# Moving one VectorE operation behind the product and the scan of its tick, in a fused convolution, state-space and attention kernel

## The edit

VectorE's multiply-add of tick 3 is issued after the product and the scan of tick 3 and no longer ahead of them. It keeps its two waits, its operands and its signal. The running maximum of the tick follows it, as the other small work does.

```diff
                         ev = sched.small_uses(T)
-                        c = sl - 1
-                        if sched.chunk(c) and r == 3:
-                            full_wait(dve, ("y", c))
-                            full_wait(dve, ("out", c - 1))
-                            nc.vector.scalar_tensor_tensor(out=ysb[:], in0=u[:, c % 2, :], scalar=dskip, in1=bank_of(("y", c))[:],
-                                                           op0=ALU.mult, op1=ALU.add).then_inc(S["dve_took"], 1)
                         if sched.scans(T):
                             wait(dve, f"lanes{T % SLOTS}", T, 16)
...
                             nc.vector.tensor_tensor_scan(
                                 hst[:, slot_of(T), :], dA[:, T % 2, :], DBU[:],
                                 carry[:, g:g + 1] if sl % CHUNKS else 0.0, ALU.mult, ALU.add).then_inc(S["scan"], 1)
+                        c = sl - 1
+                        if sched.chunk(c) and r == 3:
+                            full_wait(dve, ("y", c))
+                            full_wait(dve, ("out", c - 1))
+                            nc.vector.scalar_tensor_tensor(out=ysb[:], in0=u[:, c % 2, :], scalar=dskip, in1=bank_of(("y", c))[:],
+                                                           op0=ALU.mult, op1=ALU.add).then_inc(S["dve_took"], 1)
                         for e in ev:
                             if e[0] == "max":
                                 small_use(e)
```

## The program it belongs to

```python
y = leaky_relu(conv2d_3x3(x, conv_w1, conv_b1))
y = leaky_relu(conv2d_3x3(y, conv_w2, conv_b2))
seq = mamba(y.reshape(bN, cN, hN * wN).transpose(0, 2, 1), ...)
...
# inside mamba, for each position (d_t = delta, u_t = x, b_t, c_t from x):
h = jnp.exp(d_t[..., None] * A) * h + (d_t * u_t)[..., None] * b_t[:, None, :]
y = jnp.einsum('bdn,bn->bd', h, c_t)
...
y = (ys + x * D) * jax.nn.silu(z)
return y @ out_proj_w
...
# attention layer
attn_c = softmax(einsum('bcn,bdn->bcd', xc, xc))
attn_s = softmax(einsum('bcn,bcm->bnm', q, k))
return x + _conv1x1(w_bn, concatenate([attn_c @ x, v @ attn_s.T], axis=1))
```

## The kernel as it stood

| what | before |
|---|---|
| median of 3 runs | 8285.81 us (8284.54 to 8287.15) |
| profiled execution | 8273.81 us, span 8272.0 us |
| TensorE busy | 7526.8 us (91%), mean granted clock 0.95 |
| VectorE busy | 6384.9 us (77%) |
| ScalarE busy | 5779.3 us (70%) |
| GpSimd busy | 3397.1 us (41%) |
| DMA, share of 16 engines in the main queue | 76.2% |
| the multiply-add `ysb` | 128 times, 95.5 us busy, 390.6 us of VectorE idle before it, all for TensorE's `y` bank |

### Its profile

The page is one execution under the profiler, slowest core; times in us unless marked ns, Lnnn a source line. Parts: engine busy times, 40 slices in busy tenths (PEclk is TensorE's granted clock), DMA queues, the critical chain, the costliest instruction groups (busy, mean ns, idle before and its releaser), DMA issues. The chain is left out here.

```text
span 8272.0 us, 143757 instructions
## 1 busy us (share of the span) xinstructions
PE 7526.8 (91%) x44622; PEld 2839.9 (34%) x44622; DVE 6384.9 (77%) x10331; ACT 5779.3 (70%) x10216; POOL 3397.1 (41%) x4134
## 2 busy tenths in 40 slices
PE   9963489999999999999989999999999999999999
PEld 2321133333333333333333333333333333333333
DVE  2228888888888888888878888888888888888831
ACT  1124477777877778777777777777778777787765
POOL 0015544444444444444444444444444444444400
PEclk9986689999999999999999999999999999999999
DMA  9838878888787878787877888788787878888710
GB/s 152 134 91 218 222 198 203 208 201 207 196 209 202 200 201 205 203 207 200 204 187 201 206 204 208 195 205 207 200 206 195 209 200 202 204 201 203 184 36 12
DMA packets 856720, 1555.81 MB, mean 188 GB/s; under 512 B 401288, under 2 KB 419472, under 8 KB 855952
## 3 DMA queue, kind: packets, MB, share of 16 engines
q1 hardware_dynamic: 853904, 1546.08, 76.2%
q10 hardware_dynamic: 2048, 0.53, 0.0%
HBM read 1335.21 MB, written 193.74 MB: 185 GB/s over the span
## 5 line engine op out<-in xcount | busy, mean ns | idle before, releaser
L1264 POOL TENSOR_TENSOR hst<-hst,cbc 128x512 f32<-128x512 f32 x2048 | 2618.2, 1278 | 3575.8 <-DVE bank L1159 3553.5
L1170 DVE TENSOR_TENSOR_SCAN hst<-dA,carry,bank 128x512 f32<-128x512 f32 x1792 | 2294.2, 1280 | 142.6 <-issue 36.6
L1036 ACT ACTIVATE pr<-bank 128x512 f32<-128x512 f32 x4096 | 2224.3, 603 | 40.2 <-PE bank L936 38.8
L947 PE MATMUL bank<-pr,vt 128*32 128x512 f32 x16384 | 2244.9, 621 | 0.0
L868 PE MATMUL bank<-kx,qr 96*128 96x512 f32 x4096 | 2046.6, 501 | 201.3 <-DMA kx<-kx_d 90.8
L988 ACT ACTIVATE gains<-bank 128x512 f32<-128x512 f32 x2048 | 1222.3, 597 | 994.3 <-PE bank L868 702.3
L1042 ACT ACTIVATE dA<-lanes,small 128x512 f32<-128x512 f32 x2048 | 1502.5, 734 | 524.5 <-DMA lanes<-spread_d 492.6
L1159 DVE TENSOR_TENSOR bank<-lanes,bbc 128x512 f32<-128x512 f32 x2048 | 1517.7, 741 | 264.3 <-DMA lanes<-spread_d 237.9
L1113 DVE CUSTOM_DVE_ANT_0 gains<-bank,gains 128x512 f32<-128x512 f32 x2048 | 1371.0, 669 | 388.5 <-PE bank L868 382.2
L936 PE MATMUL bank<-qr,kr 98*128 98x512 f32 x4096 | 1392.4, 413 | 184.3 <-ACT pr L1036 164.2
L868 PEld LDWEIGHTS bank<-kx,qr 96*128 96x128 f32 x4096 | 782.0, 191 | 1597.4 <-issue 1003.9
(11 more groups left out here) (114 smaller groups left out, 5118.9 us busy)
## 6 DMA issues: line engine op xcount, KB each, us to landing
lanes<-spread_d SPq DMA_DIRECT2D x2048, 512.0 KB, 6.4
seqt<-seq_d SPq DMA_DIRECT2D x256, 128.5 KB, 4.9
spread_d<-dsp SPq DMA_DIRECT2D x128, 256.0 KB, 2.0
spread_d<-usp SPq DMA_DIRECT2D x128, 256.0 KB, 2.0
bbc<-bc_d SPq DMA_DIRECT2D x128, 256.0 KB, 3.9
cbc<-bc_d SPq DMA_DIRECT2D x128, 256.0 KB, 4.5
kx<-kx_d SPq DMA_DIRECT2D x192, 128.0 KB, 4.8
qr<-parts_d SPq DMA_DIRECT2D x192, 128.0 KB, 4.8
```

Of the source, the lines that this page charges most:

```text
L947: mm = nc.tensor.matmul(ACC[CH * h + o:CH * h + o + BLOCK, :], vt[:, t, o:o + BLOCK], pr[:, T % PRING, h, :], start=t == 0, stop=t == KT - ...
L1036: nc.scalar.activation(pr[:, T % PRING, h, :], bank_of(("S", T, h))[:], ACT.Exp).then_inc(S["p_full"], 1)
L1170: nc.vector.tensor_tensor_scan(hst[:, slot_of(T), :], dA[:, T % 2, :], DBU[:], carry[:, g:g + 1] if sl % CHUNKS else 0.0, ALU.mult, ALU.ad ...
L1264: nc.gpsimd.tensor_tensor(h, h, cbc[:, (T - 1) // GROUPS % 2, :], ALU.mult).then_inc(S["hc_in"], 1)
```

## A guess before measuring

The prediction took TensorE to bound the slice, apart from a gap at ScalarE's exponentials. Saving 0.25 us a slice over some 120 slices gives 30 us: 8286 - 30 = 8256 us, between 8195 and 8292.

## Timing with the edit

The edit hardly moved the run time (-0.31%).

The changed kernel takes 8259.51 us (median of 6 runs, 8246.64 to 8264.76), the kernel before 8285.17 us beside it (6 runs): a ratio of 0.9969, 95% interval 0.9956 to 0.9982, that is 26 us less, with 15 to 36 us in the interval. The profiled execution of the changed kernel took 8259.50 us (span 8257.7 us), 14.3 us less than that of the kernel before.

The account below looks back on a forecast made before the run.

Parts of the forecast that it names:

- TensorE is what bounds the slice: Whole slice, about 56 us: TensorE busy in nearly every stretch, apart from one 1.40 us gap waiting for ScalarE's exponentials.
- The work moves into idle time and the multiply-add still starts when the sums are ready: VectorE, tick 3: product and scan, 1.97 us together, fit into 3.49 us of idleness; VectorE leaves about 2 us ahead.
- A VectorE that runs ahead moves neither end of ScalarE's stretch: From dt's bias copy to the scores' exponentials: ScalarE is occupied without a break, which makes the 1.40 us gap.
- Half of 0.56 us a slice is saved: TensorE's waits for VectorE's running maximum: half counted as saved, 0.25 us a slice, over some 120 slices 30 us.
- The way to slower: Late multiply-add, TensorE finds the sums' bank taken: 0.3 us in each of 128 slices, about 8325 us; slower chance 0.12.
- The way to a larger gain: ScalarE, no longer held by VectorE in the ticks before, shortens the gap and the clock drop behind it; no size given.

## Afterwards

### Why the prediction was right

The change was forecast to bring 30 us, 8256 us; it brought 26 us (interval 15 to 36), 8259.5 us.

**The cause of the measured outcome.** Putting the multiply-add last let VectorE do product and scan while TensorE was adding the states, and VectorE left the tick ahead. TensorE's waits for VectorE's running maximum fell for that from 53.9 us to 8.6 in the 5500 us looked at. The part in tick 7, 0.63 us a slice, was given back at once: ticks 8 to 10 became 0.65 us longer, because TensorE must wait there for ScalarE's exponentials, and these come 11.13 us (before) and 11.14 us (after) behind the end of the dt product. What remained is in ticks 11 to 14, 0.23 us a slice, less small losses elsewhere. With only the product moved ahead the kernel took 8263.4 us, with about the same saving in tick 7 and the same giving back, so the gain does not go with the amount of work moved. Nor does all of it come in every slice: from the start of the sums to tick 14 the change saves 0.59 us in slices in which TensorE's clock stays up behind the wait for the exponentials (42.62 to 42.03 us), and nothing where it drops (42.73 and 42.88 us), which is more than half of them.

**TensorE is what bounds the slice.** This step of the prediction was too simple. It read the one gap as ScalarE's and everything else as TensorE's. With the logarithm and its two table loads left out of the kernel before, that gap vanished and the time stayed at 8284.8 us: TensorE then waited 220.3 us for VectorE where it had waited 53.9, two ticks later. VectorE ended its maximum of tick 12 at the same place, 36.93 us after the start of the sums where it had been 36.95, and was idle for only 0.6 us on the way from tick 3. So VectorE bounds this part of the slice about as tightly as ScalarE's gap does. The sum was not hurt, since the change left the gap in place.

**The work moves into idle time and the multiply-add still starts when the sums are ready.** Right in most slices. VectorE still idled ahead of the multiply-add in 72 of 96 slices, 121.9 us where it had been 312.8. In the other 24 it no longer waited; on the mean over all, the multiply-add started 0.26 us behind the end of the sums, where it had been 0.07. The lead was put at about 2 us and was 1.33 us at the end of tick 3, and 0.44 us at the end of tick 10, where VectorE now sits idle for 0.92 us, as its scan waits for ScalarE's decay, which comes behind the exponentials.

**A VectorE that runs ahead moves neither end of ScalarE's stretch.** Right, as the 11.13 and 11.14 us say. The table loads in it take 1.28 us each. The Trainium skill, "ScalarE: Activation LUTs", section "What ACT_TABLE_LOAD costs", gives about 1283 ns for one load, and the trace agrees; it adds a drain of about 1380 ns, and no such idle time shows here: the logarithm starts 0.01 us after the load ends (4075.32 + 1.28 = 4076.60, then 4076.61).

**Half of 0.56 us a slice is saved.** The half was a judgement with no sum behind it, so the nearness of 30 us and 26 us (0.20 us a slice) is in part luck. The mechanism was the right one: the part of the wait ahead of ScalarE's gap is not gained. By start-to-start times that part was 0.63 us a slice, more than the 0.37 us that the wait rows show for it, since matmuls whose ends are modelled hide some of it.

**The way to slower.** It was named as the multiply-add coming late, so that TensorE finds the bank of the sums still taken. That wait is real, but 2.5 us in all, five times, in the 96 slices, where 0.3 us in each had been put.

**The way to a larger gain.** It was named as an early ScalarE shortening the gap and the drop of the clock behind it. The gap was the same (134.8 us after 134.6), and by the timelines a slow value matmul followed it in 55 of 96 slices, where it had been 49. Such a slice is 1.3 us longer in ticks 8 to 10 than the others. In the kernel before nearly all of this is made up by tick 14 (42.73 and 42.62 us), as TensorE waits for VectorE's maximum in ticks 11 to 14 for 0.53 us on the mean in the slices without a slow matmul, and not at all in the others; in the changed kernel, with 0.21 us of such waits, 0.85 us of the 1.3 stays. The larger gain does exist once the logarithm is left out of both kernels: then the same move is worth 181 us (8284.8 to 8103.4 us), 1.42 us a slice, and VectorE's maximum of tick 12 ends 1.38 us earlier.

What is not settled: of the 26 us the profiled executions show 14, and the steps into which the time of a slice was split cannot be told apart more finely than that; that all of the net gain lies in ticks 11 to 14, and only in slices in which the clock stays up, is read from the traces. Cutting VectorE's work of tick 10 by 0.7 us gave 8271.6 us, and the move on top of it 8252.6 us, which fits but does not decide it.

### What to carry to other kernels

When two engines take turns in being late, the worth of freeing one of them is set by the next fixed chain behind it: look for an interval that starts and ends at the same places in both traces (here 11.13 us from the dt product to the exponentials), for it swallows what is saved ahead of it. An instruction that waits for another engine belongs behind those of its tick that could already run; but its price and its gain depend on what else is tight, and a change worth 26 us today can be worth 181 us when a neighbouring chain is shortened, and the shortening alone nothing without it. So two edits that touch engines which limit each other should be tried together. And a fall of TensorE's busy time is not by itself the cause of a gain: look first whether the engine that it waits for has any idle time left.

### What was not expected of the hardware

The length of a wait does not say whether TensorE's clock falls behind it. With the logarithm left out of the kernel before, the longest wait between the B and C projection and the value projection was 1.64 to 1.75 us in each of 95 slices, and slow value matmuls followed in 77 of them: in one such slice the granted clock is 0.50 (1.2 GHz) over 3 us, and eight value matmuls take 1.94 us. With the multiply-add moved as well, the longest wait was 1.56 to 1.58 us in 37 of 99 slices, and in 34 of these the matmuls stayed fast, 1.06 us at a granted clock of 1.00 (2.4 GHz); of the other 62 slices, with 0.6 to 1.4 us, one was slow. Behind the 1.4 us wait for the exponentials, with the logarithm in place, the clock dropped in about half of the slices. What else decides it stays open. TensorE's busy time for the same work fell by 146 us between the two kernels without the logarithm, whose times are 181 us apart; but TensorE waited for VectorE in both, so this is not by itself the price of the low clock. The Trainium skill, "TensorE: Matmul & The Clock Gate", "Part 1: The HAM clock gate (the 'warmup' mystery)", gives 1.2 GHz and 2.4 GHz as the clock's cold and warm level; the traces agree, as every stretch of the clock that they record is at 0.50 or 1.00, and a window shows a value between only where it holds both.

VectorE's product in tick 5 takes 1.42 us on the mean where those of the other ticks take 0.69. With the whole change it takes 1.16, with the product alone moved 1.42. GpSimd's multiplication of `ysb` with the gate runs beside it: in all 96 slices the product ends 0.56 us after that multiplication ends (spread 0.002 us), whether it began 0.43 us behind the multiplication's start, as before, or 0.68 us, as with the change. So the product seems to get under way only when GpSimd is done. No run took the GpSimd operation away.
